# Three edge loops of a graph network: row gathers indexed straight from the edge list, and a second layer whose scoring runs one turn ahead

## What was changed

In `attend_edges` the turns are unrolled. VectorE now scores turn t+1 before it sums turn t; there are three buffers of gathered rows, given back in three parts during the sums; queries are carried two turns ahead; ScalarE scales all four heads, writes the maxima to the output tile and spreads the segment marks for each turn; TensorE transposes a group ahead. In all three loops GpSimd is unrolled and takes its indices straight from the tile of all sources.

```diff
 # gat_edges, and in the same way route_and_hide
-            with pool.Fori(0, turns) as i:
-                for h in range(2):
-                    gate(pool, done[h], i + 1, passed)
-                    pool.tensor_copy(ix[h][:], g.src[:, bass.ds((i * 2 + h) * BC, BC)]).then_inc(ixd, 1)
-                    gate(pool, ixd, i * 2 + h + 1, passed)
-                    for k in range(BC):
-                        pool.indirect_dma_start(zg[h][:, k, :], None, ztable,
-                                                bass.IndirectOffsetOnAxis(ap=ix[h][:, k:k + 1], axis=0)).then_inc(z_got[h], 16)
+            for t in range(2 * turns):
+                h = t % 2
+                pool.wait_ge(done[h], t // 2 + 1)
+                for k in range(BC):
+                    col = t * BC + k
+                    pool.indirect_dma_start(zg[h][:, k, :], None, ztable,
+                                            bass.IndirectOffsetOnAxis(ap=g.src[:, col:col + 1], axis=0)).then_inc(z_got[h], 16)
 # attend_edges
-    turns = C // BC // 2
+    T = C // BC
+    KV = 3
+    cut = (0, 6, 12, BC)
+    PARTS = len(cut) - 1
-    kv = [s.sb(f"kv{h}", [P, BC, KW]) for h in range(2)]
+    kv = [s.sb(f"kv{k}", [P, BC, KW]) for k in range(KV)]
...
         @block.gpsimd
+            for t in range(T):
+                for n in range(PARTS):
+                    if t >= KV:
+                        pool.wait_ge(freed, (t - KV) * PARTS + n + 1)
+                    for k in range(cut[n], cut[n + 1]):
+                        col = t * BC + k
+                        pool.indirect_dma_start(kv[t % KV][:, k, 0:2 * MSG], None, kvtable,
+                                                bass.IndirectOffsetOnAxis(ap=g.src[:, col:col + 1], axis=0)).then_inc(got[t % KV], 16)
...
         @block.tensor
+            turn(0)
+            for n in range(T * NG):
+                if n + 1 < T * NG:
+                    turn(n + 1)
+                embed(n)
...
         @block.scalar
+            def scale(t, copies):
+                act.wait_ge(weighed, t + 1)
+                act.wait_ge(got[t % KV], 16 * BC * (t // KV + 1))
+                act.wait_ge(e_read, (t + 1) * NG)
                 for k in range(BC):
-                    for a in range(VH, HEADS):
+                    for a in range(HEADS):
+                        vv = kv[t % KV][:, k, MSG + a * OUTC:MSG + (a + 1) * OUTC]
+                        ins = act.activation(vv, vv, ACT.Copy, scale=kv[t % KV][:, k, 2 * MSG + a:2 * MSG + a + 1])
+                    ins.then_inc(scaled, 1)
+                    if copies and k % 3 == 0:
+                        copy(copies.pop(0))
...
+            for t in range(T):
+                weigh(t)
+                keep_maxima(t)
+                if t + 2 < T:
+                    map_segments(t + 2)
+                scale(t, [(t + 2) * NG + gi for gi in range(NG)] if t + 2 < T else [])
...
         @block.vector
-                for a in range(VH):
-                    vv = kv[h][:, :, MSG + a * OUTC:MSG + (a + 1) * OUTC]
-                    ln.mark(v.tensor_tensor(vv, vv, kv[h][:, :, 2 * MSG + a:2 * MSG + a + 1].to_broadcast([P, BC, OUTC]), ALU.mult))
...
                     if more:
                         ln.settle(carried)
-                        ln.mark(carry_query(1 - h, k))
-                    ln.settle(summed)
+                        if k == 1:
+                            v.sem_inc(q_used, 1)
+                        ln.mark(carry_query(t + 2, k))
...
+                    if k + 1 in cut:
+                        v.sem_inc(freed, 1)
...
-            with v.Fori(0, turns - 1) as i:
-                ln.enter(i, 2 * (9 + VH + 2 * BC + 1))
-                for h in range(2):
-                    score(i, h)
-                    sum_up(i, h, True)
-                ln.leave(turns - 1)
+            score(0)
+            for t in range(T):
+                if t + 1 < T:
+                    score(t + 1)
+                sum_up(t)
```

More of the change, by code:

```diff
@@ L905, in gat_edges @@
     ob = [s.sb(f"ob{h}", [P, BC, W]) for h in range(2)]
-    ix = [s.sb(f"ix{h}", [P, BC], U32) for h in range(2)]
     ew = s.sb("ew", [P, BC])
@@ L915, in gat_edges @@
     z_got = [s.gather_sem(f"z_got{h}") for h in range(2)]
-    dve, ixd, passed, lastd = s.sem("dve"), s.sem("ixd"), s.sem("passed"), s.sem("lastd")
+    dve, lastd = s.sem("dve"), s.sem("lastd")
     rows = g.edge256.rearrange("(p c) d -> p c d", p=P)
@@ L1426 @@
 GC = 4
-VH = 1
 def message_weights(nc, g, w, bias, wedge, wback, wout, wskip):
@@ L1509, in attend_edges @@
     ea = [s.sb(f"ea{h}", [P, BC, RAD]) for h in range(2)]
-    kv = [s.sb(f"kv{h}", [P, BC, KW]) for h in range(2)]
+    kv = [s.sb(f"kv{k}", [P, BC, KW]) for k in range(KV)]
     qd = [s.sb(f"qd{h}", [P, BC, MSG]) for h in range(2)]
     ob = [s.sb(f"ob{h}", [P, BC, W]) for h in range(2)]
-    ix = [s.sb(f"ix{h}", [P, BC], U32) for h in range(2)]
     eat = [s.sb(f"eat{h}", [RAD, GC * P]) for h in range(2)]
-    kc = [s.sb(f"kc{h}", [P, BC]) for h in range(2)]
-    qlast = s.sb("qlast", [P, MSG])
     sc = s.sb("sc", [P, HEADS, B1])
@@ L1521, in attend_edges @@
     dc = s.sb("dc", [P, S])
-    fresh = s.sb("fresh", [P, C // BC, HEADS, B1])
-    until = s.sb("until", [P, C // BC, HEADS, B1])
+    fresh = [s.sb(f"fresh{h}", [P, HEADS, B1]) for h in range(2)]
+    until = [s.sb(f"until{h}", [P, HEADS, B1]) for h in range(2)]
     pt = [s.ps(f"pt{h}") for h in range(2)]
     pe_ = [s.ps(f"pe{k}") for k in range(NG)]
[L1528 to L1533, removed]
+    got = [s.gather_sem(f"got{k}") for k in range(KV)]
+    ea_got, q_got, stored = (s.sems(x) for x in ("ea_got", "q_got", "stored"))
+    scored, weighed, scaled, done, freed, ea_used, q_used, cleared, mapped, peaked = (s.sem(x) for x in (
+        "scored", "weighed", "scaled", "done", "freed", "ea_used", "q_used", "cleared", "mapped", "peaked"))
+    turned, copied, e_ready, e_read, dve, lastd = (s.sem(x) for x in (
+        "turned", "copied", "e_ready", "e_read", "dve", "lastd"))
     rows = g.edge64.rearrange("(p c) d -> p c d", p=P)
@@ L1536, in attend_edges, with cols @@
     out = sums.rearrange("(p c) w -> p c w", p=P)
+    def cols(t):
+        return slice(t * BC, (t + 1) * BC)
     with s.block() as block:
@@ L1539, in _ @@
         def _(sp):
[L1540 to L1549, removed]
@@ L1551, in _, with load_edges @@
-            for h in range(2):
-                sp.sem_inc(stored[h], 16)
-                load(0, h)
-            with sp.Fori(0, turns - 1) as i:
-                for h in range(2):
[L1556 to L1561, removed]
+            def load_edges(t):
+                if t >= 2:
+                    sp.wait_ge(ea_used, t - 1)
+                sp.dma_start(ea[t % 2][:], rows[:, cols(t), :]).then_inc(ea_got[t % 2], 16)
@@ new lines, in load_queries @@
+            def load_queries(t):
+                if t >= 2:
+                    sp.wait_ge(q_used, t - 1)
+                sp.dma_start(qd[t % 2][:], qrows[:, cols(t), :]).then_inc(q_got[t % 2], 16)
+            for t in range(2):
+                load_edges(t)
+            for t in range(2):
+                load_queries(t)
+            for t in range(2, 4):
+                load_edges(t)
+            for t in range(T):
+                if t + 4 < T:
+                    load_edges(t + 4)
+                if t + 2 < T:
+                    load_queries(t + 2)
+                sp.wait_ge(done, t + 1)
+                sp.wait_ge(peaked, t + 1)
+                sp.dma_start(out[:, cols(t), :], ob[t % 2][:]).then_inc(stored[t % 2], 16)
@@ L1563, in _ @@
+            for h in range(2):
+                sp.wait_ge(stored[h], 16 * (T // 2))
         @block.gpsimd
         def _(pool):
[L1565 to L1572, removed]
@@ L1573, in _ @@
-            for h in range(2):
-                pool.wait_ge(got[h], 16 * BC * turns)
+            for t in range(T):
[6 more added lines that the diff above has]
+                                                bass.IndirectOffsetOnAxis(ap=g.src[:, col:col + 1], axis=0)).then_inc(got[t % KV], 16)
@@ L1576, in _ @@
+            for k in range(KV):
+                pool.wait_ge(got[k], 16 * BC * ((T - k + KV - 1) // KV))
         @block.tensor
         def _(pe):
[L1578 to L1596, removed]
@@ new lines, in turn @@
+            def turn(n):
+                t, gi = divmod(n, NG)
+                if gi == 0:
+                    pe.wait_ge(ea_got[t % 2], 16 * (t // 2 + 1))
+                if n >= 2:
+                    pe.wait_ge(copied, n - 1)
+                for z, k in enumerate(groups[gi]):
+                    ins = pe.transpose(pt[n % 2][0:RAD, z * P:(z + 1) * P], ea[t % 2][:, k, :], g.ident[:])
+                ins.then_inc(turned, 1)
+                if gi == NG - 1:
+                    pe.wait_ge(turned, n + 1)
+                    pe.sem_inc(ea_used, 1)
@@ new lines, in embed @@
+            def embed(n):
+                gi = n % NG
+                pe.wait_ge(copied, n + 1)
```

(197 more changed lines are left out.)

14 lines of the change are left out of this document (2 added, 12 removed).

## The program it belongs to

```python
src, dst = edge_index
ee = edge_attr @ W_edge.T                                  # 64 features an edge
m = x @ W_n2m.T
q, k, v = (m @ W.T + b for each)                           # 4 heads of 32
e = (ee @ We.T).reshape(-1, HEADS, OUTC)
kj = k[src] + e
alpha = einsum('ehc,ehc->eh', q[dst], kj) / sqrt(OUTC)
amax = segment_max(alpha, dst); expa = exp(alpha - amax[dst])
asum = segment_sum(expa, dst)
msg = (v[src] + e) * (expa / (asum[dst] + 1e-16))[..., None]
out = segment_sum(msg, dst)
```

## Baseline

| | |
|---|---|
| median of 3 runs | 5650.01 us (5648.71 to 5650.07) |
| the profiled execution's own time | 5646.48 us |
| its span | 5644.8 us |
| mean granted TensorE clock | 0.637 |
| VectorE busy | 3263.2 us (58%) |
| GpSimd busy | 3004.3 us (53%) |
| TensorE matmuls busy | 2188.8 us (39%) |
| ScalarE busy | 1565.5 us (28%) |
| first gathers of the first layer, second layer, routing | 267.9, 2226.2, 4082.4 us |
| last gathers of the same | 1308.0, 3424.5, 5392.4 us |

### Its profile

How to read it: one execution, slowest core, us unless ns; L and a number is a source line. 1 busy time by engine, 2 the same in 40 slices (tenths; PEclk the granted TensorE clock), 3 DMA queues, 4 the chain that set the end, 5 groups by cost and what they waited for, 6 DMA issues and landing times. The chain is left out here.

```text
span 5644.8 us, 51557 instructions
## 1 busy us (share of the span) xinstructions
PE 2188.8 (39%) x8512; PEld 1622.2 (29%) x8512; DVE 3263.2 (58%) x9684; ACT 1565.5 (28%) x4608; POOL 3004.3 (53%) x3137
## 2 busy tenths in 40 slices
PE   0400000002318987445455452310566656566400
PEld 0300000001216763333333331110445544445300
DVE  4467677776893236888888886784322222222217
ACT  1133333332003321555555552102122212122100
POOL 3477777775000005666666664103477777777750
PEclk9855555556659998555555555655578877778755
DMA  2478887784008004555555552001311211111115
GB/s 78 99 266 299 300 293 290 291 301 156 22 8 367 0 12 138 196 192 195 191 194 198 187 196 73 16 0 37 59 36 40 42 35 38 40 38 40 35 49 194
DMA packets 248172, 739.70 MB, mean 131 GB/s; under 512 B 85474, under 2 KB 140556, under 8 KB 218412
## 3 DMA queue, kind: packets, MB, share of 16 engines
q1 hardware_dynamic: 111596, 487.98, 23.5%
q0 software_dynamic: 121760, 237.55, 15.8%
q10 hardware_dynamic: 14752, 13.51, 0.8%
HBM read 459.94 MB, written 278.91 MB: 131 GB/s over the span
## 5 line engine op out<-in xcount | busy, mean ns | idle before, releaser
L1958 POOL DMA_INDIRECT x1l_ge<-rtable,x1l_ix x1024 | 976.5, 954 | 328.4 <-issue 302.0
L1571 POOL DMA_INDIRECT g1e_kv<-kvtable,g1e_ix x782 | 819.0, 1047 | 261.4 <-issue 224.2
L952 POOL DMA_INDIRECT g0e_zg<-ztable,g0e_ix x782 | 769.1, 983 | 262.7 <-issue 225.8
L1593 PE MATMUL g1e_pe<-g_wedge,g1e_eat 64*128 64x128 f32 x1564 | 417.1, 441 | 588.0 <-ACT g1e_eat L1610 582.7
L1593 PEld LDWEIGHTS g1e_pe<-g_wedge,g1e_eat 64*128 64x128 f32 x1564 | 349.5, 323 | 685.0 <-ACT g1e_eat L1610 679.2
L1624 ACT ACTIVATE g1e_kv<-g1e_kv 128x32 f32<-128x32 f32 x2346 | 501.7, 307 | 4.9
L761 PE MATMUL car_pr<-car_diag,g_ones 128*128 128x128 f32 x24 | 9.5, 501 | 1227.0 <-DVE car_diag L716 1227.0
L2099 PE MATMUL x1l_ph<-x1l_xt,x1r_w 128*128 128x320 f32 x1280 | 383.9, 460 | 248.3 <-ACT x1l_ht L2143 247.7
L999 DVE SCALAR_TENSOR_TENSOR g0e_ob<-g0e_ob,g0e_wd,g0e_zg 128x256 f32<-128x256 f32 x782 | 380.8, 487 | 71.3 <-ACT g0e_zg L1022 12.7
L2109 PE MATMUL x1l_py<-x1r_w,x1l_ht 128*128 128x256 f32 x1600 | 366.2, 390 | 25.4 <-DVE x1l_yb L2015 25.4
L618 POOL DMA_INDIRECT qfirst<-g1p_q,qs_ai x50 | 49.1, 982 | 602.8 <-DVE qkv_out L1782 601.6
(11 more groups left out here) (439 smaller groups left out, 5084.7 us busy)
## 6 DMA issues: line engine op xcount, KB each, us to landing
gat_sums<-g0e_ob SPq DMA_DIRECT2D x46, 2193.0 KB, 8.3
g0e_ea<-in_edge_attr SPq DMA_DIRECT2D x46, 2176.0 KB, 13.9
msg_sums<-g1e_ob SPq DMA_DIRECT2D x46, 1156.0 KB, 4.2
qfirst<-f_zero SPq DMA_DIRECT2D x46, 1088.0 KB, 27.0
g1e_qd<-qfirst SPq DMA_DIRECT2D x46, 1088.0 KB
expert_outputs<-x1l_yb SPq DMA_DIRECT2D x40, 640.0 KB, 3.0
x1g_y<-expert_outputs SPq DMA_DIRECT2D x10, 2560.0 KB
g1e_ea<-in_edge_attr SPq DMA_DIRECT2D x46, 544.0 KB
```

What stands on the lines that cost most here:

```text
L952: pool.indirect_dma_start(zg[h][:, k, :], None, ztable, bass.IndirectOffsetOnAxis(ap=ix[h][:, k:k + 1], axis=0)).then_inc(z_got[h], 16)
L1571: pool.indirect_dma_start(kv[h][:, k, 0:2 * MSG], None, kvtable, bass.IndirectOffsetOnAxis(ap=ix[h][:, k:k + 1], axis=0)).then_inc(got[h], 16)
L1593: ins = pe.matmul(pe_[gi][:, z * P:(z + 1) * P], eat[n % 2][:, z * P:(z + 1) * P], wedge[:], start=True, stop=True)
L1958: pool.indirect_dma_start(ge[k][:, c, :], None, table, bass.IndirectOffsetOnAxis(ap=ix[k][:, c:c + 1], axis=0)).then_inc(got[k], 16)
```

## Expected

GpSimd's gathers were taken to pace the loops, nearly level with VectorE in the second layer's; 46 + 32 + 150 = 228 us, 8 kept back, gave 5650 - 220 = 5430 us. The range, its limits not given, allows a small part of unrolling's cost.

## On the chip

New time over old: 0.9973, so close to no change.

The changed kernel takes 5632.82 us (median of 8 runs, 5629.36 to 5637.05) beside 5648.76 us before (8 runs of the same session). The ratio is 0.9973, with an interval of 0.9963 to 0.9982: 16 us less, where 220 us were forecast.

The account below looks back on a forecast made before the run.

Parts of the forecast that it names:

- the copy of indices with its wait costs 1.0 us a turn there, 78 us in all: First layer's and routing loops: dropping index copy and wait saves 46 us over 46 turns and 32 us over 32.
- VectorE loses the fourth head, the small copies and the wait for products: Second layer's loop: VectorE loses 0.74 us scaling, about 0.6 us copies, most of 2.0 us wait a turn; keeps about 21.7.
- ScalarE stays under both other engines: Second layer's loop: ScalarE takes 3.6 us more scalings and about 1 us copies, some 19 us a turn in all.
- 23.0 us with a margin for their disturbing each other: Second layer's loop: GpSimd at 22.7 us and VectorE nearly level, so 23.0 us a turn instead of about 26.6.
- 157 us at the most: Second layer's loop: 3.4 to 3.6 us less over 46 turns, about 157 us at most, 150 us likely.
- Three buffers take GpSimd's 110.8 us wait for a free one away: Second layer's loop: with three buffers and no copy, GpSimd no longer waits 110.8 us for VectorE to free a buffer.
- GpSimd needs 819.0 + 224.2 us for its gathers: Second layer's loop: GpSimd needs only gathers and their gaps, 1043 us, or 22.7 us a turn.
- Unrolled code could lengthen the gap before each gather: Risk in the unrolled loops: 0.15 us more before each of 2588 gathers costs 388 us, time about 5810 us; chance not given.

## Looking back

### Why the prediction was wrong

The forecast was 5430 us, 220 us less; measured were 5632.82 us, 16 us less. **The main cause is a transfer that the forecast's sum did not contain:** on the sync engine's queue the query load of turn t+2 stands behind the edge load of turn t+4, which waits for TensorE's transposes, so VectorE waits 271.8 us in 42 turns of the second layer's loop, about 6.5 us each. With nothing changed but the order of these two loads (and the first release of a query buffer after the first scoring) the kernel took 5540.91 us, 92 us less than the change as it was; with a third edge buffer and the order kept it took 5528.19 us, 105 us less.

Point by point:

- *The gathers set the pace of the first layer's and the routing loop, and the copy of indices with its wait costs 1.0 us a turn there, 78 us in all.* The bound was right, nearly so in the first layer, and the price was twice too high. These two loops alone, changed, gave 38 us (5646.29 to 5608.17 us). The wait after a copy, 0.81 us, was counted whole, but a gather without a copy before it still has the ordinary gap of 0.30 us: 0.81 + 0.20 - 0.30 = 0.71 us a turn, 23 us in 32 routing turns, where the time from first to last gather fell by 20.5 us. In the first layer the same sum gives 33 us and about 15 us came. GpSimd, quicker now, waits 22.4 us in 20 turns for VectorE to release a buffer, where it had waited 0.3 us.
- *VectorE loses the fourth head, the small copies and the wait for products, and keeps about 21.7 us of work a turn.* Right in kind, and more than forecast: 20.3 us in a turn's length for 23.07 us before, and the wait for TensorE's products fell from 93.1 us to nothing.
- *ScalarE stays under both other engines.* Right: 17 us busy a turn for the 19 us forecast.
- *So the turn is the longer of GpSimd's and VectorE's work, 23.0 us with a margin for their disturbing each other.* This is the step that failed. It took a turn as the work of two engines, and left out what VectorE has to wait for when the sums carry queries two turns ahead. The turn took about 26.6 us, as before, of which 6.1 us in the turn shown were the wait for the query load; carrying queries two turns ahead and scoring before the sums had moved that load's landing onto the path. The loop became 23 us longer than before (1251 us for 1228 us). A smaller slip is in the sum: 3.4 to 3.6 us a turn over 46 turns is 156 to 166 us, and not 157 us at the most.
- *Three buffers take GpSimd's 110.8 us wait for a free one away.* Not with the loads in this order: it waited 121.4 us. With the query load freed, 0.3 to 2.1 us.
- *GpSimd needs 819.0 + 224.2 us for its gathers.* Both terms were too small. A duration read at the old pace was carried to a new neighbour: a gather took 1120 ns and no longer 1047 ns, and 1119 to 1144 ns once the query load was freed, with more long gathers beside VectorE's sums. And the 224.2 us left out the ordinary gaps that come back where the copies stood: once the load was freed they were 236 to 237 us. With the second tensor operands of multiply, sums and query carries read from PSUM, a part of the computation left out and a third edge buffer, a gather took 946 ns and the kernel 5388.87 us; with those operands but the loads as in the change, 5612.38 us, only 20 us less than the changed kernel. So the stretching is real and worth about 140 us once the load is freed, but behind the load.
- *Unrolled code could lengthen the gap before each gather.* It did not: 0.30 us before and after. The packets of the instruction queues rose from 49 to 119 and from 15 to 34 without a wait that shows.

Of the shortfall of about 204 us, 40 us are the two other loops (78 forecast, 38 measured), and 92 to 105 us came back when the query load was freed. The rest, 60 to 70 us, is of the size of what the gathers took beyond the count: 875 to 895 us for 819.0, with 12 to 13 us more of gaps. That is an estimate from these rows, not a run.

What was not run: the third row buffer, the fourth head on ScalarE, and scoring ahead of the sums, each by itself.

### What to carry to other kernels

When a schedule looks a turn further ahead, list every transfer with the wait that stands before it in its own queue, not only the work of the engines: a queue that issues in order makes each load as late as the latest condition ahead of it. Put the load that is needed first ahead of a load that waits for another engine, or give the latter one more buffer. A duration that includes being held up by a neighbour engine is no constant; it changes with how densely the neighbour works.

### What the runs showed of the hardware

A gather issued by GpSimd takes 946 ns when nothing holds it up. If it begins while VectorE multiplies two SBUF operands of 128x2176 float32 (2425 ns), it ends 0.81 to 0.83 us after the multiply does, and takes 2.0 to 3.2 us, by where it began. With one operand in PSUM the multiply is as long, and the gather is back at 0.94 us. Gathers that lie inside VectorE's additions, which take one operand from PSUM in every kernel here, or that begin inside its reduction, which has one input, took 0.94 to 0.99 us in the same turns. The Trainium skill, page "SBUF — State Buffer", section "Who interferes with whom", states that a VectorE instruction with two SBUF inputs contends with a GpSimd instruction that reads SBUF, and that one blocks the other fully. The traces agree with that rule for the gather, down to the disappearance of every long one with the PSUM operands. In the other direction they show no hold in the multiply's duration: with a gather already under way when it began, the multiply still took 2.42 to 2.43 us in the kernel before and in the changed one.

Short instructions do it too: with their second tensor operand in PSUM, none of 289 gathers beside the sums was over 1.3 us, where 58 of 228 were in the kernel with a third edge buffer and the operands in SBUF. How many are held up differs between kernels. In the kernel before, a sum and a query carry of VectorE took about 0.63 us together, and 10 of 192 gathers beside them were long; in the changed kernel the pair took 0.53 us, and 30 of 141 were, with 2.61 us for one gather over some ten sums and carries. These are two carries and two sums of the changed kernel:

```profile
2901.20 0.35 DVE L1671 SCALAR_TENSOR_TENSOR g1e_qd<-g1e_qd,g1e_keep 128x128 f32<-128x128 f32 x1
2901.47 0.35 DVE L1726 SCALAR_TENSOR_TENSOR g1e_ob<-g1e_ob,g1e_keep,g1e_kv 128x132 f32<-128x132 f32 x1
2901.73 0.35 DVE L1671 SCALAR_TENSOR_TENSOR g1e_qd<-g1e_qd,g1e_keep 128x128 f32<-128x128 f32 x1
2901.99 0.35 DVE L1726 SCALAR_TENSOR_TENSOR g1e_ob<-g1e_ob,g1e_keep,g1e_kv 128x132 f32<-128x132 f32 x1
```

They start every 0.27 us and overlap. That the closer sequence is what makes more gathers long was not tested by itself, and neither was why the pair became shorter; with the unrolling, the waits between the instructions are for constants and no longer for values that a loop register makes.
